# Head of a fused quantised MLP and expert layer: statistics, load order and a second low-rank bank

## The chip, the cores and the metric

The kernel runs on one core of one Trainium2 chip. The metric is the device time of one execution in microseconds (us). Engines are named as in the profile: PE is TensorE, DVE is VectorE, ACT is ScalarE, POOL is GpSimd, SP is SyncE.

## The reference

`x` is 2 x 1024 tokens of width 512. After a layer norm two branches are computed and joined:

```
xn = layernorm(x)
W  = NF4[codes] * scales (blocks of 64);  lin(x, i) = x W_i^T + (x A_i^T) B_i^T      rank 16
o  = lin((lin(xn,0) + lin(xn,1) + lin(xn,2)) / 3, 3);   x1 = xn + o
s  = x1 + down(silu(gate(x1)) * up(x1))           width 1792, same quantised lin
ratio  = mean|xn[307:]| / (mean|xn[:307]| + 1e-8)       per batch
scores = softmax([xn, ratio] @ gate_w + gate_b);  top 2 of 3 experts
j      = experts chosen for the first token of the batch, used for the whole batch
g  = silu(sum_i top_val_i * (act_j(xn w1_j + b1_j) w2_j + b2_j))
out = x + s * g
```

The three experts' activations are tanh, gelu and silu.

## The kernel before, in words

Matrix products run in float16 pairs: each operand is split into a high half (ScalarE copies it to float16) and a low half (VectorE subtracts the high half from the original), and `three` (L1251 to L1253) issues high x high, high x low and low x high into one PSUM bank. A tile is twelve such products of 512 columns.

*Head.* Tokens are 16 tiles of 128. For the first batch (tiles 0 to 7) VectorE takes the statistics (`stats`, `aggregate`), ScalarE the square root (`stds`), VectorE the reciprocal and the shift (`scales`, that is `reciprocals` and `shifts`), ScalarE the sum of absolute values of the normalised row (`absolute_raw`), VectorE then normalises in place (`normalise`). TensorE transposes a tile (`transpose`), ScalarE and VectorE copy its halves out (`token_high`, `token_low`), TensorE makes the gate's product (`router`) and the sum over partitions of the absolute sums (`strengths`). From tile 0's logits and the strengths VectorE chooses the first expert (`choose`, L860 to L877) and writes its number to `idx`. All three first-layer matrices are loaded beforehand (`load_all_w1`); with the number known, ScalarE and VectorE make the halves of the chosen one (L625, `first_w_low` L980) and TensorE starts. `busy` (L1333) issues products that nobody reads, from a buffer that VectorE has zeroed (`stack`, L793).

*Expert stage.* Four expert runs (n = 0 to 3, two per batch) of sixteen tiles each: eight of the first layer (t) and eight of the second (s). Four PSUM banks rotate. Beside them ScalarE and VectorE decode the sixteen pieces of the four attention matrices (a 4-bit table lookup written as ramps), in steps dealt out by hand to the tiles (`SLOT_STEPS`, `first_steps`). Piece p = 4 * n + k; pieces with k = 0 and k = 3 take a low-rank product from TensorE (`attn_lora`, L1288 to L1291), all in one PSUM bank, `ABA`, so each waits until VectorE has merged the one before (`amerged`). Second batch tiles are normalised, transposed and routed during n = 0 and n = 1 (`router` after tiles s of n = 1, L1272, waits for `token_low`).

Each engine works through its list in order. SyncE's list sets the order of the loads, waits included: `load_codes(p)` waits for `amerged` to reach p - 3; `load_w(j, n, w)` waits until the halves of the matrix before are made (`w_ready`), and `expert(n)` waits for the number of run n:

```
            for p in (4, 5, 6):
                load_codes(p)
            j = expert(2)
            load_w(j, 2, 0)
```

ScalarE makes the high half of the next run's first matrix (`w_high`, L597) at tile s = 2, VectorE the low half (`w_low`, L974) at s = 3.

*Main stage.* From about 231 us TensorE multiplies x1 through fourteen units of the MLP, without gaps; the change leaves it as it is but for the number of rows in the low-rank products (`unit_lora`) and one wait ahead of the first ones.

Of the kernel before, what the change touches and what calls it, by code (L numbers as in the profile page):

```python
# [23 lines left out]
P = 128  # L24
# [68 lines left out]
def build(nc, x, attn_codes, attn_scales, attn_scales_o, unit_codes, unit_scales, factors_a, factors_b, gate_w, gate_tail, gate_b, w1, b1, w2, b2,  # L93
          eye, region, m_store, a_store, b_store, out):
    ctx = ExitStack()
    with ctx:
# [55 lines left out]
        s_au = stack[:, 0:2 * D].rearrange("p (g n) -> p g n", g=2)  # L152
        s_ad = stack[:, 2 * D:2 * D + I]
        s_bu = stack[:, 2 * D + I:2 * D + 3 * I].rearrange("p (g n) -> p g n", g=2)
        s_bd = stack[:, 2 * D + 3 * I:NA + NBR]
# [48 lines left out]
        shift = sb("shift", [P, HALF], F32)  # L204
# [43 lines left out]
        shift_ready = sem("shift_ready")  # L248
# [10 lines left out]
        lora_zero = sem("lora_zero")  # L259
        stack_zero = sem("stack_zero")  # L260
# [131 lines left out]
        def _(sp):  # L392
# [53 lines left out]
            load_all_w1()  # L446
# [16 lines left out]
            for p in (4, 5, 6):  # L463
                load_codes(p)
# [11 lines left out]
            load_codes(11)  # L476
            load_scales_o(2)
            load_w(j, 3, 1)
# [46 lines left out]
        def _(gp):  # L525
# [8 lines left out]
            gp.wait_ge(lora_zero, 1)  # L534
            gp.wait_ge(stack_zero, 1)
# [5 lines left out]
            for tile, p0, store, h, first, rows in ((0, 0, b_store, 0, R * NBR, 3 * R), (0, 64, b_store, 1, R * NBR, 3 * R),  # L541
                                                    (2, 0, a_store, 0, R * NA, 3 * R), (2, 64, a_store, 0, R * NA, 3 * R),
                                                    (4, 0, a_store, 1, R * NA, 3 * R),
                                                    (1, 0, b_store, 0, B3, R), (1, 32, b_store, 0, B3, R), (1, 64, b_store, 1, B3, R),
                                                    (3, 0, a_store, 0, A3, R), (3, 32, a_store, 1, A3, R), (3, 64, a_store, 0, A3, R)):
                gp.dma_start(lora[p0:p0 + rows, tile, :], rows_of(store, h, first, rows, D)).then_inc(lora_in, 16)
            for p0, ha, hb in ((0, 0, 0), (32, 0, 1), (64, 1, 0)):
# [11 lines left out]
        def _(act):  # L559
# [11 lines left out]
            def absolute_raw(t):  # L571
                act.wait_ge(shift_ready, t // 2 + 1)
# [969 lines left out]
```

## Time and profile before

| what | us |
|---|---|
| median of three runs (lowest, highest) | 729.78 (729.42, 730.96) |
| the profiled execution | 729.98 |
| its span, first to last instruction | 728.3 |
| TensorE busy | 702.0 |
| VectorE busy | 544.0 |
| ScalarE busy | 398.7 |

A busy time is the time in which the engine had at least one instruction running, weight loads of TensorE not counted. The difference of the span to the profiled execution's time is what lies around the instructions.

### The profile page before, as it was taken

Reading aid. Unit: us, or ns where it says so; the run is one execution under the profiler, and the core shown is the slowest. Engines: PE = TensorE matmul, PEld = TensorE weight load, DVE = VectorE, ACT = ScalarE, POOL = GpSimd, SP = SyncE. Lnnn points to the kernel's source line nnn. Section 1 sums busy time; section 2 is a strip of 40 time slices with the busy share of each in tenths; the row PEclk is TensorE's granted clock in tenths of the full one; section 3 lists DMA queues with packets and bytes.
Section 4 is the critical chain, followed back from the end, with each engine's and each line's share of the span. In section 5 each row is a group of like instructions: output and inputs, shape, how many; then the busy total and the mean of one; then the engine's idle time right before and its main releaser. Section 6 shows DMA issues by size and latency. Waiting matters only on the chain.

```text
span 728.3 us, 10893 instructions
## 1 busy us (share of the span) xinstructions
PE 702.0 (96%) x3510; PEld 330.2 (45%) x3510; DVE 544.0 (75%) x949; ACT 398.7 (55%) x656; POOL 12.9 (2%) x27
## 2 busy tenths in 40 slices
PE   4899997999899999999999999999999999999996
PEld 2544453444344445455544444444444444444443
DVE  7787686778899994677786676676767668997644
ACT  4678764789857755576656464453636442421111
POOL 0014000000000000000000000000000000000000
PEclk9999998999999999999999999999999999999999
DMA  7933031442116221211211211101120335301111
GB/s 276 328 132 56 15 128 47 144 140 66 58 60 202 60 86 30 79 37 58 86 49 62 61 33 58 56 31 58 58 58 30 103 128 190 157 1 58 58 48 67
DMA packets 31605, 62.81 MB, mean 86 GB/s; under 512 B 4896, under 2 KB 5120, under 8 KB 31136
## 3 DMA queue, kind: packets, MB, share of 16 engines
q1 hardware_dynamic: 29744, 56.44, 23.7%
q0 software_dynamic: 1824, 5.91, 2.7%
q8 instruction: 19, 0.31, 0.2%
q14 instruction: 18, 0.15, 0.1%
HBM read 53.24 MB, written 9.09 MB: 86 GB/s over the span
## 4 chain that ended last, share of the span: by engine, by line
PE 86%; DVE 6%; issue 3%; ACT 3%; DMA 2%; DVEq 0%; SPq 0%; ACTq 0%
PE ps L1251 27%; PE ps L1253 27%; PE ps L1252 27%; DVE suma L935 2%; DMA codes<-in_unit_codes 1%; PE ps L1453 1%; PE ps L1333 1%; PE ps L1263 1%; ACT term L585 1%; PE ps L1305 1%; DMA reg_b<-in_w 1%; DVE reg_c L1126 1%; ACT reg_d L674 1%; DVE reg_a L832 0%; DVE stack L793 0%
## 5 line engine op out<-in xcount | busy, mean ns | idle before, releaser
L585 ACT ACTIVATE term<-codes,tbias 128x512 f32<-128x512 int32 x290 | 190.8, 715 | 11.5 <-DVE suma L935 10.0
L1251 PE MATMUL ps<-reg_b,reg_c 128*128 (+1 forms) x448 | 169.8, 379 | 0.0
L1252 PE MATMUL ps<-reg_b,reg_c 128*128 (+1 forms) x448 | 169.8, 379 | 0.0
L1253 PE MATMUL ps<-reg_b,reg_c 128*128 (+1 forms) x448 | 169.8, 379 | 0.0
L935 DVE SCALAR_TENSOR_TENSOR suma<-term,suma 128x512 f32<-128x512 f32 x174 | 119.3, 686 | 16.9 <-ACT term L585 13.4
L1152 DVE SCALAR_TENSOR_TENSOR reg_d<-ps,reg_d 128x512 f32<-128x512 f32 x56 | 38.6, 690 | 92.5 <-PE ps L1253 80.5
L735 ACT ACTIVATE reg_d<-reg_d 128x512 f16<-128x512 f32 x56 | 35.4, 631 | 112.8 <-DVE reg_d L1152 112.8
L1251 PE MATMUL ps<-reg_c,reg_d 128*128 128x512 f16 x224 | 84.9, 379 | 0.0
L1252 PE MATMUL ps<-reg_c,reg_d 128*128 128x512 f16 x224 | 84.9, 379 | 0.0
L1253 PE MATMUL ps<-reg_c,reg_d 128*128 128x512 f16 x224 | 84.9, 379 | 0.0
L731 ACT ACTIVATE reg_d<-ps 128x512 f32<-128x512 f32 x56 | 33.3, 595 | 76.4 <-PE ps L1253 76.4
L1252 PEld LDWEIGHTS ps<-reg_b,reg_c 128*128 128x128 f16 x448 | 43.8, 98 | 52.9
L1253 PEld LDWEIGHTS ps<-reg_b,reg_c 128*128 128x128 f16 x448 | 43.8, 98 | 52.9
L1251 PEld LDWEIGHTS ps<-reg_b,reg_c 128*128 128x128 f16 x448 | 43.8, 98 | 52.8
L642 ACT ACTIVATE reg_c<-suma 128x512 f32 (+1 forms) x42 | 26.3, 626 | 56.3 <-DVE suma L1053 55.9
L1251 PE MATMUL ps<-reg_a,reg_b 128*128 128x512 f16 x128 | 48.5, 379 | 1.8 <-DVE reg_b L980 1.8
L1251 PE MATMUL ps<-reg_b,reg_d 128*128 128x512 f16 x128 | 49.5, 387 | 0.0
L1252 PE MATMUL ps<-reg_b,reg_d 128*128 128x512 f16 x128 | 49.3, 386 | 0.0
L1253 PE MATMUL ps<-reg_b,reg_d 128*128 128x512 f16 x128 | 49.3, 385 | 0.0
L1253 PE MATMUL ps<-reg_a,reg_b 128*128 128x512 f16 x128 | 48.5, 379 | 0.0
L1252 PE MATMUL ps<-reg_a,reg_b 128*128 128x512 f16 x128 | 48.5, 379 | 0.0
L1157 DVE TENSOR_TENSOR reg_d<-reg_d 128x512 f16<-128x512 f32 x56 | 38.5, 687 | 11.1 <-ACT reg_d L735 11.1
(187 smaller groups left out, 894.6 us busy)
## 6 DMA issues: line engine op xcount, KB each, us to landing
codes<-in_unit_codes SPq DMA_DIRECT2D x42, 256.0 KB, 2.7
scl<-in_unit_scales SPq DMA_DIRECT2D x84, 128.0 KB, 2.9
reg_b<-in_w SPq DMA_DIRECT2D x7, 1024.0 KB, 5.6
codes<-in_attn_codes SPq DMA_DIRECT2D x16, 256.0 KB, 2.7
m_store<-reg_c POOLq DMA_DIRECT2D x2, 2048.0 KB, 8.4
reg_c<-in_w SPq DMA_DIRECT2D x4, 768.0 KB, 10.8
reg_c<-in_x SPq DMA_DIRECT2D x2, 1024.0 KB, 14.3
reg_b<-in_x SPq DMA_DIRECT2D x3, 512.0 KB, 6.0
```

What stands on the lines that cost most here:

```text
L585: nc.scalar.activation(term[:, e, :], codes_k, ACT.Relu, bias=tbias[:, ws, e:e + 1], scale=NF4_TERMS[e][0] * (WS if ws else 1.0)).then_inc ...
L642: nc.scalar.activation(units[:, col(slot, 1), 0, k * PC:(k + 1) * PC].rearrange("p a n -> p (a n)"), mine, ACT.Copy).then_inc(uhi, 1)
L674: nc.scalar.activation(hmix[:, c, 0, f, :], ps[:, g % TILE_BANKS, :], func, bias=b1t[:, slot, f:f + 1], scale=1.0 / WS).then_inc(act_ready, 1)
L731: nc.scalar.activation(sgate[:, r, :], ps[:, GATE, :], ACT.Silu, scale=1.0 / WS).then_inc(silu_done, 1)
L735: nc.scalar.activation(hffn[:, r, 0, :], h32[:, r % 2, :], ACT.Copy).then_inc(h_hi, 1)
L935: ins = vector.scalar_tensor_tensor(a, term[:, step, :], NF4_CAPS[step - 1] * factor, other, ALU.min, ALU.add)
L1126: vector.scalar_tensor_tensor(mix[:, s, :], ps[:, g % TILE_BANKS, :], coef[:, b:b + 1, 1, s], mix[:, s, :], ALU.mult, ALU.add).then_inc(ou ...
L1152: vector.scalar_tensor_tensor(h32[:, r % 2, :], ps[:, UP, :], 1.0 / WS, sgate[:, r, :], ALU.mult, ALU.mult).then_inc(h_ready32, 1)
L1157: vector.tensor_tensor(hffn[:, r, 1, :], h32[:, r % 2, :], hffn[:, r, 0, :], ALU.subtract).then_inc(h_ready, 1)
L1251: mm(dst, stationary(0), moving(0), start=first, stop=False)
L1252: mm(dst, stationary(0), moving(1), start=False, stop=False)
L1253: return mm(dst, stationary(1), moving(0), start=False, stop=last)
```

## The change

The absolute sum is taken of mean - x, without the reciprocal, so that it needs only the mean; the shares, by which the sums are weighted over the tokens, are multiplied with the reciprocals instead. All loads of the first batch of x stand first in SyncE's list, then the identity, the gate's arrays, the first-layer matrices, and the factors behind them. The low-rank factors are packed to 96 and 48 rows without rows of zeros between, so that neither `lora` nor `stack` is zeroed; the products read only these rows. The fillers read `ones`, 256 columns instead of 512, 12 and 16 of them instead of 20 and 12. The orders of ScalarE, VectorE and TensorE in the head change, `idx` is written one instruction earlier, and tile 5 is transposed behind the first expert tile instead of ahead of it. The third run's weights go ahead of codes 5 and 6, the fourth run's ahead of codes 7 and 9. The low-rank products of pieces 11 and 15 use a second bank, `ABA2`, which is also the first of the units' banks; those now wait for all sixteen pieces.

```diff
...
         ps = ctx.enter_context(nc.psum_tensor("ps", [P, 8, 512], F32))
-        ABA, UBA, GATE, UP, DOWN = 5, 6, 0, 1, 2
+        ABA, ABA2, UBA, GATE, UP, DOWN = 5, 6, 6, 0, 1, 2
         C_BANKS, X1_BANKS = (4, 5, 0, 1), (2, 3, 4, 5)
         ROUTER, STRENGTH, IDLE_BANK = 4, 128, 7
         FIRST_TOKEN_BANKS = (0, 1, 2, 3, 5, 6, 7, 5)
+
+        def aba_bank(n, k):
+            return ABA2 if n >= 2 and k else ABA
+
+        def aba_after(n, k):
+
+            users = [4 * m + j for m in range(n + 1) for j in (0, 3) if (m, j) < (n, k) and aba_bank(m, j) == aba_bank(n, k)]
+            return users[-1] + 1 if users else 0
         def token_bank(t):
             return FIRST_TOKEN_BANKS[t] if t < HALF else 6 + t % 2
...
-            load_x(0)
-            load_x(1)
+            for q in range(5):
+                load_x(q)
             sp.dma_start(ident[:, :], eye).then_inc(eye_in, 16)
-            load_x(2)
             for dst, src in ((gw[:, :, :], gate_w), (share[:, :, :], region), (gtail[:, 0, :], gate_tail.to_broadcast([P, E])),
                              (gtail[:, 1, :], gate_b.to_broadcast([P, E]))):
                 sp.dma_start(dst, src).then_inc(router_in, 16)
-            load_x(3)
-            load_x(4)
+            load_all_w1()
             sp.dma_start(factor[:, 0:FA], factors_a).then_inc(factors_in, 16)
             sp.dma_start(factor[:, FA:FA + FB], factors_b).then_inc(factors_in, 16)
...
             load_x(6)
             j = expert(0)
             load_w(j, 1, 0)
             load_b1(j, 1)
             load_w(j, 1, 1)
-            for p in (4, 5, 6):
-                load_codes(p)
+            load_codes(4)
             j = expert(2)
             load_w(j, 2, 0)
             load_b1(j, 2)
             load_w(j, 2, 1)
-            load_codes(7)
-            load_scales_o(1)
-            for p in (8, 9, 10):
-                load_codes(p)
+            load_codes(5)
+            load_codes(6)
             j = expert(3)
             load_w(j, 3, 0)
             load_b1(j, 3)
-            load_codes(11)
+            load_codes(7)
+            load_scales_o(1)
+            load_codes(8)
+            load_w(j, 3, 1)
+            for p in (9, 10, 11):
+                load_codes(p)
             load_scales_o(2)
-            load_w(j, 3, 1)
             for p in (12, 13, 14, 15):
                 load_codes(p)
...
             def rows_of(store, h, first, rows, width):
                 return store[h, :, :].rearrange("p n -> (p n)")[first:first + rows * width].rearrange("(r n) -> r n", n=width)
             A3, B3 = R * NA + 3 * R * D, R * NBR + 3 * R * D
-            for tile, p0, store, h, first, rows in ((0, 0, b_store, 0, R * NBR, 3 * R), (0, 64, b_store, 1, R * NBR, 3 * R),
-                                                    (2, 0, a_store, 0, R * NA, 3 * R), (2, 64, a_store, 0, R * NA, 3 * R),
...
-                                                    (3, 0, a_store, 0, A3, R), (3, 32, a_store, 1, A3, R), (3, 64, a_store, 0, A3, R)):
+                                                    (1, 0, b_store, 0, B3, R), (1, R, b_store, 0, B3, R), (1, 2 * R, b_store, 1, B3, R),
...
             def absolute_raw(t):
-                act.wait_ge(shift_ready, t // 2 + 1)
+                act.wait_ge(stats_ready, t + 1)
                 if t >= NTERM:
                     act.wait_ge(abs_done, t - NTERM + 1)
-                nc.scalar.activation(term[:, t % NTERM, :], token_tile(t), ACT.Abs, bias=shift[:, t:t + 1], scale=rstd[:, t:t + 1],
+                nc.scalar.activation(term[:, t % NTERM, :], token_tile(t), ACT.Abs, bias=mv[:, t, 0:1], scale=-1.0,
                                      accum_out=absum[:, t:t + 1]).then_inc(abs_done, 1)
             def token_high(t):
                 nc.scalar.activation(pr[:, t0:t1, :], lgs[:, t0:t1, :], ACT.Exp).then_inc(exp_ready, 1)
             nc.scalar.activation(warm[:, :], epst[:, :], ACT.Sqrt)
+            absolute_raw(0)
             stds(0, 2)
-            absolute_raw(0)
             absolute_raw(1)
+            absolute_raw(2)
             stds(2, 4)
+            for t in range(3, 6):
+                absolute_raw(t)
+            stds(4, 8)
             token_high(0)
-            absolute_raw(2)
-            stds(4, 6)
-            absolute_raw(3)
-            absolute_raw(4)
-            stds(6, 8)
-            for t in range(5, HALF):
-                absolute_raw(t)
+            absolute_raw(6)
+            absolute_raw(7)
             for t in range(1, 4):
                 token_high(t)
             act.wait_ge(abs_done, HALF)
...
             vector.memset(idx[:, :], 0).then_inc(setup_done, 2)
-            vector.memset(lora[:, 0:5, :], 0.0).then_inc(lora_zero, 1)
-            vector.memset(stack[:, :], 0.0).then_inc(stack_zero, 1)
...
-            def shifts(g, t0, t1):
-                vec.wait_ge(rstd_ready, g + 1)
-                vector.scalar_tensor_tensor(shift[:, t0:t1], mv[:, t0:t1, 0], -1.0, rstd[:, t0:t1], ALU.mult,
-                                            ALU.mult).then_inc(shift_ready, 1)
-
             def normalise(t):
-                vec.wait_ge(rstd_ready, t // 2 + 1 if t < HALF else HALF // 2 + 1)
+                vec.wait_ge(rstd_ready, (1, 1, 2, 2, 3, 3, 3, 3)[t] if t < HALF else 4)
                 if t < HALF:
                     vec.wait_ge(abs_done, t + 1)
                 vector.tensor_scalar(token_tile(t), token_tile(t), mv[:, t, 0:1], rstd[:, t:t + 1], ALU.subtract,
...
                 vector.tensor_tensor(one, l1, l0, ALU.is_gt)
-                vector.tensor_tensor(none, l0, l1, ALU.is_ge)
-                vector.tensor_tensor(low, l0, l1, ALU.min)
                 link(vector.tensor_tensor(high, l0, l1, ALU.max))
                 link(vector.tensor_scalar(over, l2, high, 2.0, ALU.is_gt, ALU.mult))
-                link(vector.tensor_tensor(over, over, one, ALU.max))
-                vector.tensor_scalar(idx[:, 2 * b:2 * b + 1], over, float(E - 1), None, ALU.min).then_inc(idx_ready, 1)
+                vector.tensor_tensor(idx[:, 2 * b:2 * b + 1], over, one, ALU.max).then_inc(idx_ready, 1)
+                vector.tensor_tensor(over, over, one, ALU.max)
+                vector.tensor_tensor(none, l0, l1, ALU.is_ge)
+                link(vector.tensor_tensor(low, l0, l1, ALU.min))
             def choose_second(b):
...
-            def scales(g):
-                reciprocals(g, 2 * g, 2 * g + 2)
-                shifts(g, 2 * g, 2 * g + 2)
-
             stats(0)
             stats(1)
             aggregate(0, 2)
             stats(2)
-            scales(0)
             stats(3)
             aggregate(2, 4)
+            reciprocals(0, 0, 2)
+            stats(4)
             normalise(0)
-            stats(4)
-            scales(1)
             stats(5)
             aggregate(4, 6)
+            reciprocals(1, 2, 4)
             normalise(1)
             stats(6)
-            scales(2)
             stats(7)
             aggregate(6, 8)
+            normalise(2)
+            normalise(3)
             vec.wait_ge(router_in, 16 * 4)
             vector.tensor_scalar(gw6[:, :, 0:E], gw[:, :, :], WS, None, ALU.mult).then_inc(gw_ready, 1)
             vec.wait_ge(gw_ready, 1)
             vector.scalar_tensor_tensor(gw6[:, :, E:2 * E], gw[:, :, :], WS, gw6[:, :, 0:E], ALU.mult,
                                         ALU.subtract).then_inc(gw_ready, 1)
+            reciprocals(2, 4, 8)
+            vec.wait_ge(rstd_ready, 3)
+            link(vector.tensor_tensor(share[:, 0:HALF, :], share[:, 0:HALF, :],
+                                      rstd[:, 0:HALF].unsqueeze(2).to_broadcast([P, HALF, 2]), ALU.mult))
             token_low(0)
-            scales(3)
-            normalise(2)
+            normalise(4)
+            normalise(5)
             first_logits(0)
-            for t in range(3, 7):
-                normalise(t)
             abs_sums(0)
             vec.wait_ge(eye_in, 16)
             vector.tensor_scalar(ident64[:, :], ident[:, :], WS, None, ALU.mult).then_inc(ident_ready, 1)
+            token_low(1)
             choose(0)
-            for t in range(1, 4):
-                token_low(t)
+            token_low(2)
+            token_low(3)
             vec.wait_ge(idx_ready, 1)
             j = vec.value_load(idx[0:1, 0:1], min_val=0, max_val=E - 1)
             for k in range(KT):
                 first_w_low(j, k)
+            normalise(6)
             normalise(7)
             choose_second(0)
             token_low(4)
-            token_low(5)
             def factor_low(i):
...
                 pe.wait_ge(xt_lo, HALF)
-                if n or k:
-                    pe.wait_ge(amerged, 4 * n + (1 if k else 0))
+                if aba_after(n, k):
+                    pe.wait_ge(amerged, aba_after(n, k))
                 rows = slice(n * P, (n + 1) * P)
                 if k == 0:
-                    mm(ps[:, ABA, :], lora[:, 0, rows], lora[:, 2, :], start=True, stop=False)
-                    mm(ps[:, ABA, :], lora[:, 0, rows], lora[:, 4, :], start=False, stop=True).then_inc(aba_ps, 1)
+                    mm(ps[:, aba_bank(n, k), :], lora[0:6 * R, 0, rows], lora[0:6 * R, 2, :], start=True, stop=False)
+                    mm(ps[:, aba_bank(n, k), :], lora[0:3 * R, 0, rows], lora[0:3 * R, 4, :], start=False, stop=True).then_inc(aba_ps, 1)
                 else:
-                    mm(ps[:, ABA, :], lora[:, 3, rows], lora[:, 1, :], start=True, stop=True).then_inc(aba_ps, 1)
+                    mm(ps[:, aba_bank(n, k), :], lora[0:3 * R, 3, rows], lora[0:3 * R, 1, :], start=True, stop=True).then_inc(aba_ps, 1)
             def unit_lora(u, pieces, spread=False):
...
                         pe.wait_ge(stack_in, 16 * 6)
+                        pe.wait_ge(amerged, ATTN)
                         pe.wait_ge(usum, 3 * u + k + 2)
...
+            idle = ones[:, :].bitcast(F16)
+
             def busy(n):
                 for _ in range(n):
-                    mm(ps[:, IDLE_BANK, :], stack[:, 0:P], stack[:, 0:D], start=True, stop=True)
-
-            pe.wait_ge(stack_zero, 1)
-            busy(20)
+                    mm(ps[:, IDLE_BANK, 0:2 * P], idle[:, 0:P], idle, start=True, stop=True)
+
+            pe.wait_ge(setup_done, 2)
+            busy(12)
             transpose(0)
             transpose(1)
+            transpose(2)
+            transpose(3)
             pe.wait_ge(gw_ready, 2)
             router(0)
-            for t in range(2, 6):
-                transpose(t)
             strengths(0)
-            busy(12)
+            transpose(4)
+            busy(16)
             for n in range(2 * B):
...
                     first_loras(g)
-                    if n == 0 and t in (0, 1):
-                        transpose(6 + t)
+                    if n == 0 and t == 0:
+                        transpose(5)
+                        transpose(6)
+                    if n == 0 and t == 1:
+                        transpose(7)
```

## Rows read from the trace of the kernel before

**Rows 1.** Page, part 1: busy time (share of the span) and instructions of TensorE.
```profile
PE 702.0 (96%) x3510; PEld 330.2 (45%) x3510; DVE 544.0 (75%) x949; ACT 398.7 (55%) x656; POOL 12.9 (2%) x27
```

**Rows 2.** Timeline of VectorE, head: start, duration, engine, line, operation.
```profile
3.51 2.94 DVE L793 MEMSET stack<- 128x3456 uint32 x1 [0.67 <-issue]
6.36 1.23 DVE L805 BATCH_NORM_STATS2 bst<-reg_b 128x6 f32<-128x512 f32 x2
...
18.80 1.92 DVE L826 TENSOR_SCALAR reg_b<-reg_b,mv,rstd 128x512 f32<-128x512 f32 x4
...
22.19 0.16 DVE L863 TENSOR_SCALAR ratio<-ps 128x1 f32<-128x1 f32 x1 [1.05 <-PE ps L1278]
...
23.83 0.14 DVE L877 TENSOR_SCALAR idx<-rk 1x1 int32<-1x1 f32 x1
23.90 1.86 DVE L832 TENSOR_TENSOR reg_a<-ps,reg_a 128x512 f16<-128x512 f32 x3
25.71 2.50 DVE L980 SCALAR_TENSOR_TENSOR reg_b<-reg_c,reg_b 128x512 f16<-128x512 f16 x4
```

**Rows 3.** Timeline of ScalarE, head.
```profile
24.93 2.19 ACT L625 ACTIVATE reg_b<-reg_c 128x512 f16 x4 [3.78 <-DVE idx L877]
...
31.83 1.33 ACT L585 ACTIVATE term<-codes,tbias 128x512 f32<-128x512 int32 x2
```

**Rows 4.** Timeline of TensorE: first expert's first, a transpose, fifth tile's first.
```profile
26.55 0.38 PE L1251 MATMUL ps<-reg_a,reg_b 128*128 128x512 f16 x1 [1.78 <-DVE reg_b L980]
...
29.14 0.60 PE L1263 MATMUL ps<-ident,reg_b 128*128 128x128 f32 x4
...
38.39 0.38 PE L1251 MATMUL ps<-reg_a,reg_b 128*128 128x512 f16 x1
```

**Rows 5.** DMA issues at 0.88, 2.26 and 26.01 us: KB each, us to landing.
```profile
reg_b<-in_x SPq DMA_DIRECT2D x1, 256.0 KB, 3.8
...
reg_b<-in_x SPq DMA_DIRECT2D x1, 512.0 KB, 5.2
...
codes<-in_attn_codes SPq DMA_DIRECT2D x1, 256.0 KB, 5.6
```

**Rows 6.** Windows: length, busy time of engines, granted clock, DMA share, GB/s.
```profile
6.00:9.00 3.00, 2.40 (x6) 0.87 (x7) 2.96 (x9) 0.62 (x2) 0.00 (x0) 1.00 0.55 149
...
25.50:27.75 2.25, 1.20 (x6) 0.60 (x7) 2.25 (x5) 2.25 (x6) 0.00 (x0) 1.00 0.57 180
...
14.40:18.40 4.00, 0.35 (x9) 0.29 (x9) 2.74 (x12) 4.00 (x12) 0.00 (x0) 0.99 1.05 396
18.40:21.90 3.50, 3.50 (x17) 3.20 (x18) 2.61 (x9) 2.75 (x7) 0.00 (x0) 0.53 1.08 411
...
118.60:124.30 5.70, 5.65 (x22) 2.20 (x23) 2.45 (x4) 1.48 (x3) 0.00 (x0) 0.52 0.10 26
```

**Rows 7.** Timeline of VectorE, second batch's choice of its first expert.
```profile
88.54 0.14 DVE L877 TENSOR_SCALAR idx<-rk 1x1 int32<-1x1 f32 x1
```

**Rows 8.** Timeline of SyncE's DMA queue, 60 to 130 us.
```profile
72.77 29.13 SPq L403 DMA_DIRECT2D codes<-in_attn_codes  x3
102.66 0.39 SPq L432 DMA_DIRECT2D reg_b<-in_w  x1
```

**Rows 9.** Timeline of ScalarE and VectorE around 110 us, with releasers.
```profile
108.15 1.91 ACT L597 ACTIVATE reg_b<-reg_b 128x2048 f16<-128x2048 f32 x1 [4.92 <-DMA reg_b<-in_w]
...
111.19 0.69 DVE L832 TENSOR_TENSOR reg_a<-ps,reg_a 128x512 f16<-128x512 f32 x1 [4.53 <-ACT reg_a L580]
```

**Rows 10.** Timeline of TensorE around 115 us.
```profile
111.94 0.35 PE L1272 MATMUL ps<-gw,reg_a 128*128 128x6 f16 x8 [1.41 <-DVE reg_a L832]
...
118.65 0.38 PE L1272 MATMUL ps<-gw,reg_a 128*128 128x6 f16 x8 [3.75 <-DVE reg_a L832]
```

**Rows 11.** Timelines of TensorE and VectorE, fourth expert.
```profile
187.16 0.38 PE L1288 MATMUL ps<-reg_f 128*128 128x512 f16 x1 [2.09 <-DVE reg_e L967]
...
191.67 0.69 DVE L1074 TENSOR_TENSOR reg_d<-act,reg_d 128x512 f16<-128x512 f32 x1 [1.87 <-ACT reg_d L674]
```

More of the change, by code:

```diff
@@ L151, in build @@
         stack = sb("stack", [P, NA + NBR], F16)
[L152 to L155, printed above, removed]
+        s_au = stack[0:3 * R, 0:2 * D].rearrange("p (g n) -> p g n", g=2)
+        s_ad = stack[0:3 * R, 2 * D:2 * D + I]
+        s_bu = stack[0:3 * R, 2 * D + I:2 * D + 3 * I].rearrange("p (g n) -> p g n", g=2)
+        s_bd = stack[0:3 * R, 2 * D + 3 * I:NA + NBR]
         codes = sb("codes", [P, 4, PC], I32)
@@ L247, in build @@
         w_in = [sem(f"w{w + 1}_in") for w in range(2)]
-        shift_ready = sem("shift_ready")
         first_w_in = [sem(f"first_w_in{k}") for k in range(KT)]
@@ L258, in build @@
         lora_in = sem("lora_in")
-        lora_zero = sem("lora_zero")
-        stack_zero = sem("stack_zero")
         pre_ps = sem("pre_ps")
@@ L533, in _ @@
             gp.wait_ge(factors_stored, 16 * 4)
-            gp.wait_ge(lora_zero, 1)
-            gp.wait_ge(stack_zero, 1)
             def rows_of(store, h, first, rows, width):
@@ L540, in _ @@
             A3, B3 = R * NA + 3 * R * D, R * NBR + 3 * R * D
-            for tile, p0, store, h, first, rows in ((0, 0, b_store, 0, R * NBR, 3 * R), (0, 64, b_store, 1, R * NBR, 3 * R),
-                                                    (2, 0, a_store, 0, R * NA, 3 * R), (2, 64, a_store, 0, R * NA, 3 * R),
+            for tile, p0, store, h, first, rows in ((0, 0, b_store, 0, R * NBR, 3 * R), (0, 3 * R, b_store, 1, R * NBR, 3 * R),
+                                                    (2, 0, a_store, 0, R * NA, 3 * R), (2, 3 * R, a_store, 0, R * NA, 3 * R),
                                                     (4, 0, a_store, 1, R * NA, 3 * R),
-                                                    (1, 0, b_store, 0, B3, R), (1, 32, b_store, 0, B3, R), (1, 64, b_store, 1, B3, R),
-                                                    (3, 0, a_store, 0, A3, R), (3, 32, a_store, 1, A3, R), (3, 64, a_store, 0, A3, R)):
+                                                    (1, 0, b_store, 0, B3, R), (1, R, b_store, 0, B3, R), (1, 2 * R, b_store, 1, B3, R),
+                                                    (3, 0, a_store, 0, A3, R), (3, R, a_store, 1, A3, R), (3, 2 * R, a_store, 0, A3, R)):
                 gp.dma_start(lora[p0:p0 + rows, tile, :], rows_of(store, h, first, rows, D)).then_inc(lora_in, 16)
-            for p0, ha, hb in ((0, 0, 0), (32, 0, 1), (64, 1, 0)):
+            for p0, ha, hb in ((0, 0, 0), (R, 0, 1), (2 * R, 1, 0)):
                 gp.dma_start(stack[p0:p0 + R, 0:NA], rows_of(a_store, ha, 0, R, NA)).then_inc(stack_in, 16)
@@ L627, in _ @@
             token_high(4)
-            token_high(5)
             def factor_high(i):
@@ L675, in _ @@
                                                  bias=b1t[:, slot, f:f + 1], scale=1.0 / WS).then_inc(act_ready, 1)
-                            if n == 0 and t in (1, 2):
+                            if n == 0 and t in (0, 1, 2):
                                 token_high(5 + t)
@@ L966, in attn_step @@
                         vec.wait_ge(aba_ps, 2 * n + (1 if k == 0 else 2))
-                        vector.scalar_tensor_tensor(target, ps[:, ABA, :], 1.0 / (AS * BS), target, ALU.mult,
+                        vector.scalar_tensor_tensor(target, ps[:, aba_bank(n, k), :], 1.0 / (AS * BS), target, ALU.mult,
                                                     ALU.add).then_inc(amerged, 1)
@@ L1075, in _ @@
                                          ALU.subtract).then_inc(hmix_ready, 1)
-                    if n == 0 and t in (1, 2):
+                    if n == 0 and t in (0, 1, 2):
                         token_low(5 + t)
@@ L1109, in _ @@
                         coefficients(0)
-                        reciprocals(HALF // 2, HALF, NST)
+                        reciprocals(3, HALF, NST)
                     if n == 0:
```

2 lines of the change are left out of this document (removed).

## The prediction

> **What bounds the kernel now.** I read the page's busy times first: TensorE is busy for 702.0 of the 728.3 us [rows 1], so this change, which takes no matmul of weight away, can win only its idle time and what it loses at the lower clock. The chain of waits then says where: the head, a stop near 115 us, a stop near 187 us, and the tail, which the change does not touch. The timelines of those three places carry the argument.
>
> In the head VectorE is busy with memsets until about 6.4 us and only then takes the first statistics [rows 2], although the first tile of x had landed at 0.88 + 3.8 = 4.7 us [rows 5]. From there VectorE is the chain: its list runs nearly without a gap to the index of the first expert, 23.83 us [rows 2]; ScalarE waits for just that index [rows 3], and TensorE's first product of the expert follows 26.55 - 23.83 = 2.72 us behind it [rows 4]. The weights were there before; the index was late.
>
> Near 115 us SyncE is the cause. It holds the third expert's weights behind three code loads, of which the last waits for a buffer, and so issues them at 102.66 us [rows 8], although the index for them was written at 88.54 [rows 7]. ScalarE then stands 4.92 us before the weights, VectorE 4.53 us before ScalarE [rows 9], and TensorE 1.41 and 3.75 us before VectorE [rows 10], after which it runs at the lower clock until about 124.3 [rows 6].
>
> Near 187 us a low-rank product waits 2.09 us for VectorE to empty its bank [rows 11].
>
> **The change, part by part.** *The head.* The two memsets go, and x is first in the queue. VectorE can start at 4.7. The second pair of tiles took 5.2 us to land from its issue, and is now issued about half a microsecond sooner, so lands near 6.9; VectorE gets there at about 6.3 and I charge 0.5 us. From there it must do, up to the index: eight statistics at 1.23/2 = 0.61 (4.9), six normalisations at 1.92/4 = 0.48 (2.9), two low halves at 1.86/3 = 0.62 (1.2), and about 28 small instructions (aggregates, reciprocals, the gate's two halves, the scaling of the shares, the first logits, the choice) at (23.83 - 22.19)/10 = 0.16 (4.6) [rows 2]. The shifts are gone, and three of the choice's small instructions now stand behind the index; both are in that count. Sum 4.7 + 0.5 + 4.9 + 2.9 + 1.2 + 4.6 = 18.8 us for the index, 5.0 sooner. Absolute sums from the mean cost ScalarE the same pass; they no longer wait for the reciprocal, and the price, one scaling of the shares, is one of the 28. Router and strength product are not late: TensorE has little else by then.
>
> Behind the index stand two low halves instead of three, 1.2 us, so ScalarE's 1.1 us (24.93 - 23.83) to the first weight pass still sets the pace, and the first product comes at 18.8 + 2.72 = 21.5 instead of 26.55. From this go three deductions. First, one more token tile is transposed behind the first expert's start: at most the 0.60 us of that row [rows 4], overlapped 0.45. Second, the clock. The fillers shrink to 12 and 16 products of half the columns. The trace shows TensorE falling to the lower of its levels, 1.2 GHz (0.53 mean), from 18.4 to 21.9, after four microseconds in which it was busy for 0.35 us; it came back after 3.5 us of back-to-back transposes, and near 119 us after 5.7 us of products [rows 6]. In the new order continuous work (a transpose, the fillers, the expert) begins about 4.5 us ahead of the first product. The expert thus runs low for 0 to 1.2 us, which costs half of that: 0.3.
>
> The Trainium skill ("TensorE: Matmul & The Clock Gate", Part 4: PE-mode transpose) says that a transpose does not count as work towards the full clock. The rise at 21.9 behind nothing but transposes speaks against it here [rows 6]; by the page only the fillers would count, one transpose later, and the loss would be about 0.8 us instead of 0.3.
>
> Third, what is late next: DMA. Before the fifth tile TensorE needs the last of the batch's transposed halves, and ScalarE does that behind the first code steps. The codes landed at 26.01 + 5.6 = 31.6 us [rows 5], the step began at 31.83 [rows 3], and tile five began at 38.39 [rows 4], 6.6 us later at most. The bytes ahead of the codes don't change. Only the queue's idle shares can close: 0.45 of 6 to 9 us (1.35) and 0.43 of 25.5 to 27.75 (0.97) [rows 6]. So the codes land at 31.6 - 2.3 = 29.3 at the best that these rows show, and tile five would begin at 29.3 + 6.6 = 35.9 if all 6.6 were needed: 2.5 us gained. Without that limit it gains 5.0 - 0.45 - 0.3 = 4.25. Those are the bounds; ScalarE waited for TensorE for part of the 6.6, so I take a value nearer to the upper one, **3.6 us**. The first expert's bias row rides in the same queue and falls in the same bounds.
>
> *Weights ahead of codes.* Codes five and six of the list go behind the third expert's two loads. The index comes 14 us ahead of the old issue, a load takes about 5.5 (102.66 to 108.15), so ScalarE finds the weights when it gets to them. VectorE's 4.53 us of idle time vanish, and with it all but 0.6 of TensorE's 1.41 + 3.75 = 5.16: the last token's low half stays behind the 2.3 us weight pass on VectorE. With no long stop the clock need not fall: 5.65 us of work at 0.52 [rows 6] cost 5.65 x 0.48 = 2.7. Gain 4.5 + 2.7 = **7.2 us**; bounds 4.5 (the clock falls all the same) and 7.9 (no stop left). Moved past: codes seven and eight now stand behind the fourth expert's first matrix, codes nine to eleven behind its second, both held until VectorE has halved the matrix before. That is two tiles into the third expert's first layer; the ninth codes are first used eight tiles later, at 29.14 - 26.55 = 2.6 us each [rows 4], which covers it. If that cover were gone, each microsecond of it would stop ScalarE's in-order list, and TensorE with it.
>
> *The second bank.* The 2.09 us wait at 187 goes. VectorE, next in turn, idled 1.87 us for the tile that this wait delayed [rows 11] and then has no slack of that size, so **1.9 us**; bounds 0 and 2.1. The low-rank products of the units now also wait for all sixteen pieces. The product of the two halves, which follows at once, has that same wait before, so it costs nothing.
>
> *Nothing expected:* products over 96 and 48 rows instead of 128. No row has fewer rows; bounds are no gain and the 0.38 us of such a product [rows 11], a few times, hidden in a stream; I take none. GpSimd loses two waits but still waits for the factors, which come later.
>
> **Sum.** 3.6 + 7.2 + 1.9 = 12.7 us. The profiled execution took 729.98 us (span 728.3 and 1.7 around it): 717.3. The median of the runs shown is 0.2 lower, so **717.1 us**.
>
> **Rivals.** (1) *DMA keeps the head:* x and the weights share one queue with the same bytes, and the codes land only as much sooner as the smaller idle share gives, 1.0 us: the head gains 1.2, the sum is 10.3, 719.5 us. For it: the queue is full from 18.4 to 21.9 (share 1.08); against: 0.55 from 6 to 9 [rows 6]. Chance 0.17. (2) *VectorE takes the place of the bank and of the weights:* its idle time ahead of 191.67 is nearly the last it has there [rows 11], and the routers' waits near 115 stay long enough for the clock to fall: 3.6 + 4.5 + 0 = 8.1, 721.7 us. Chance 0.09. (3) *All upper bounds:* 4.25 + 7.9 + 2.1 = 14.3, 715.5, or 714 if the landing of the second pair costs nothing and the head's list is shorter than counted. Chance 0.15. (4) *The cold start, and the other side:* if neither short fillers nor transposes raise the clock, the expert begins at 1.2 GHz. Rising 5.7 us into it, as at 119 us, it costs 2.8 instead of 0.3, 719.6 us, chance 0.08; the kernel becomes slower than before only if TensorE stays low for more than 2 x 12.7 = 25 us, through five of the first expert's sixteen tiles at 2 x 2.6. No stretch of the trace comes near; chance 0.03. The page's rule on transposes alone stands between: 717.6 us, chance 0.05, as the rise at 21.9 is against it.
>
> **How the numbers follow.** My forecast has the rest, 0.43, with a range of its own from 715.5 to 718.7. Eight times in ten: below 713.8 I leave 0.05, and above 721.0 the larger part of (2) and the slow end of (4), 0.12. A difference of 0.2% (1.5 us) is about what the measurement can tell from none. Only (4)'s last case is slower, 0.03; no change would need two of the three parts to fail whole, 0.02; faster 0.95.
>
> **What would show it.** Head: first statistics below 5 us, index near 18.8, first product near 21.5, granted clock 1 soon after; a wait for the transposed half ahead of tile five is DMA's share. At 115: the weights' issue close behind the second index, no ScalarE wait for them, a granted clock of 1 throughout. At 187: no wait at that product, and VectorE's idle ahead of the sixth tile's half gone. I am wrong if TensorE is idle by more than about 24 us before the first product, or if stops of equal length turn up later on the same engine.

## The result, and the profile after

The changed kernel takes 727.56 us (median of 7 runs, 726.16 to 728.02) against 730.36 us (729.42 to 734.06) of the kernel before beside it: ratio 0.9955, interval 0.9939 to 0.9972. It is faster by about 3 us where 12.7 us were forecast, and the time lies above the forecast range. The profiled execution took 726.19 us, span 724.5, 3.8 less than before.

The page's first part, as [rows 1]: TensorE has four instructions less and is busy longer.

```profile
PE 703.3 (97%) x3506; PEld 326.7 (45%) x3506; DVE 539.4 (74%) x943; ACT 398.2 (55%) x655; POOL 12.9 (2%) x27
```

Timelines of the head after, VectorE, then ScalarE (as [rows 2, 3]), and of the second batch's index (as [rows 7]):

```profile
4.39 0.69 DVE L801 BATCH_NORM_STATS2 bst<-reg_b 128x6 f32<-128x512 f32 x1 [2.93 <-DMA reg_b<-in_x]
...
18.69 0.15 DVE L865 TENSOR_TENSOR idx<-rk 1x1 int32<-1x1 f32 x1
...
86.79 0.15 DVE L865 TENSOR_TENSOR idx<-rk 1x1 int32<-1x1 f32 x1
```

```profile
19.81 2.19 ACT L624 ACTIVATE reg_b<-reg_c 128x512 f16 x4 [2.76 <-DVE idx L865]
...
30.28 1.33 ACT L585 ACTIVATE term<-codes,tbias 128x512 f32<-128x512 int32 x2 [1.29 <-DMA codes<-in_attn_codes]
```

SyncE's queue after, as [rows 8]: the third expert's weights leave 0.9 us behind the index (86.79).

```profile
87.69 0.38 SPq L436 DMA_DIRECT2D reg_b<-in_w  x1
```

TensorE's timeline after: the last fillers, the expert's first product and tile five (as [rows 4]), the third expert's routers ([rows 10]), low-rank products of the attention ([rows 11]) and of two units.

```profile
17.50 1.91 PE L1327 MATMUL ps<-ones 128*128 128x256 f16 x16
21.43 0.58 PE L1242 MATMUL ps<-reg_a,reg_b 128*128 128x512 f16 x1 [2.02 <-DVE reg_b L971]
...
36.75 0.38 PE L1242 MATMUL ps<-reg_a,reg_b 128*128 128x512 f16 x1 [1.23 <-ACT reg_d L672]
...
112.61 0.36 PE L1263 MATMUL ps<-gw,reg_a 128*128 128x6 f16 x8 [0.53 <-DVE reg_a L823]
...
177.12 0.38 PE L1279 MATMUL ps<-reg_f 96*128 96x512 f16 x1
177.43 0.39 PE L1280 MATMUL ps<-reg_f 48*128 48x512 f16 x1
177.75 0.39 PE L1242 MATMUL ps<-reg_a,reg_b 128*128 128x512 f16 x1
...
195.99 0.39 PE L1282 MATMUL ps<-reg_f 48*128 48x512 f16 x1
...
379.16 0.38 PE L1244 MATMUL ps<-reg_b,reg_c 128*128 x1
379.47 0.62 PE L1297 MATMUL ps<-stack 48*128 x8
380.02 0.39 PE L1242 MATMUL ps<-reg_c,reg_d 128*128 128x512 f16 x1
...
588.64 0.39 PE L1300 MATMUL ps<-stack 48*128 48x512 f16 x1
```

Windows after, as [rows 6]: length, busy time of the engines, granted clock, DMA share, GB/s.

```profile
21.40:24.80 3.40, 3.37 (x9) 1.17 (x10) 3.26 (x11) 1.08 (x3) 0.00 (x0) 0.51 1.00 409
112.00:119.00 7.00, 6.47 (x37) 2.93 (x37) 5.12 (x9) 2.32 (x4) 0.00 (x0) 1.00 0.37 115
```

And the same places of the stream in the kernel before, TensorE's timeline:

```profile
205.71 0.38 PE L1291 MATMUL ps<-reg_f 128*128 128x512 f16 x1
...
231.87 0.39 PE L1251 MATMUL ps<-reg_a,reg_f 128*128 128x512 f16 x1 [0.68 <-DVE reg_f L1134]
...
385.89 0.38 PE L1253 MATMUL ps<-reg_b,reg_c 128*128 x1
386.10 0.61 PE L1305 MATMUL ps<-stack 128*128 x8
386.55 0.38 PE L1251 MATMUL ps<-reg_c,reg_d 128*128 128x512 f16 x1
...
592.54 0.38 PE L1308 MATMUL ps<-stack 128*128 128x512 f16 x1
```

Read the lead, the start before minus the start after of the same product. It is 26.55 - 21.43 = 5.12 us at the first product, 1.64 at tile five, 205.71 - 195.99 = 9.72 in the fourth expert. The stops of [rows 10, 11] are gone but for 0.53 us. In the stretch behind, TensorE stops only once in the kernel before, 0.68 us at 231.87, and not at all in the changed one, which should add to the lead. Still it falls: 592.54 - 588.64 = 3.9. The units' low-rank products show where. Before, the eight of 386.10 start 0.21 behind their forerunner and the next product 0.45 later. After, it is 0.31 and 0.55. Each passage from a product over 128 or 96 rows to one over 48, and each one back, takes 0.31 or 0.32 from start to start instead of 0.217; from 128 to 96 rows it is 0.22 (176.90 to 177.12). Call a low-rank product, or a row of them, between two full products a visit: there are 31 in the units and 8 in the attention, so 39 x 2 x 0.10 = 7.8 us. The lead gives nearly the same: behind the stop it falls from 9.56 (232.53 - 222.97) to 3.9 over 27 visits, 0.21 each, 8.2 for 39. A kernel that stops near 231.87 anyway loses somewhat less, as part of the passages' time ahead of it goes into that stop.

TensorE's weight loads show what changes with the 0.10. First after, then before:

```profile
378.95 0.10 PEld L1244 LDWEIGHTS ps<-reg_b,reg_c 128*128 128x128 f16 x1
379.47 0.44 PEld L1297 LDWEIGHTS ps<-stack 48*128 48x128 f16 x8 [0.42 <-issue]
380.02 0.10 PEld L1242 LDWEIGHTS ps<-reg_c,reg_d 128*128 128x128 f16 x1
380.03 0.10 PEld L1243 LDWEIGHTS ps<-reg_c,reg_d 128*128 128x128 f16 x1
```

```profile
385.67 0.10 PEld L1253 LDWEIGHTS ps<-reg_b,reg_c 128*128 128x128 f16 x1
385.89 0.65 PEld L1305 LDWEIGHTS ps<-stack 128*128 128x128 f16 x8
386.50 0.10 PEld L1251 LDWEIGHTS ps<-reg_c,reg_d 128*128 128x128 f16 x1
```

Before, the load for the product of 386.10 starts at 385.89, beside the product ahead of it. After, it starts only at 379.47, with its own product, and so does the first 128-row load behind (380.02). A load takes 0.10, as long as the gap that opens. That it is the load's own time which stands in the stream is argued from these equal lengths; the trace only shows that the load no longer starts ahead, and not what holds it back.

### The profile page after: what moved, and what is told of

It reads as the page before. It is cut to its first block, busy times and chain, and to the rows that moved or that the text cites. A ratio compares the mean times of both kernels' runs of the same rounds, so it can differ in the third digit from the quotient of the medians.

```text
span 724.5 us, 10881 instructions
## 1 busy us (share of the span) xinstructions
PE 703.3 (97%) x3506; PEld 326.7 (45%) x3506; DVE 539.4 (74%) x943; ACT 398.2 (55%) x655; POOL 12.9 (2%) x27
## 4 chain that ended last, share of the span: by engine, by line
PE 93%; DVE 3%; issue 1%; DMA 1%; ACT 1%; SPq 0%; ACTq 0%; DVEq 0%
PE ps L1242 29%; PE ps L1243 29%; PE ps L1244 29%; PE ps L1408 2%; PE ps L1297 1%; PE ps L1451 1%; DMA ident<-in_eye 1%; DVE suma L926 1%; PE ps L1300 1%; PE ps L1254 1%; DVE reg_c L1117 1%; PE ps L1327 0%; DVE reg_a L823 0%; SPq L401 0%; ACT reg_d L672 0%
## 5 line engine op out<-in xcount | busy, mean ns | idle before, releaser
L1242 PE MATMUL ps<-reg_a,reg_b 128*128 128x512 f16 x128 | 49.2, 384 | 3.2 <-DVE reg_b L971 2.0
L1243 PE MATMUL ps<-reg_a,reg_b 128*128 128x512 f16 x128 | 49.2, 385 | 0.0
L1244 PE MATMUL ps<-reg_a,reg_b 128*128 128x512 f16 x128 | 49.0, 383 | 0.0
L1242 PE MATMUL ps<-reg_b,reg_d 128*128 128x512 f16 x128 | 48.6, 379 | 0.0
L1244 PE MATMUL ps<-reg_b,reg_d 128*128 128x512 f16 x128 | 48.5, 379 | 0.0
L1243 PE MATMUL ps<-reg_b,reg_d 128*128 128x512 f16 x128 | 48.5, 379 | 0.0
```

The lines of the kernel that those rows point to most:

```text
L1242: mm(dst, stationary(0), moving(0), start=first, stop=False)
L1243: mm(dst, stationary(0), moving(1), start=False, stop=False)
L1244: return mm(dst, stationary(1), moving(0), start=False, stop=last)
```

## The experiments

Theory A is that the passages between 48 and more rows take back 7.8 us. Its rivals, and the theories on the head, stand in the expectations.

**All 128 rows.** The changed kernel, with the unused rows zeroed by GpSimd, which is idle then, from 0.95 to 9.0 us.

```diff
+            nc.gpsimd.memset(lora[:, 0:5, :], 0.0).then_inc(pool_zero, 1)
+            nc.gpsimd.memset(stack[:, :], 0.0).then_inc(pool_zero, 1)
...
-    mm(ps[...], lora[0:3 * R, 0, rows], lora[0:3 * R, 4, :], ...)
+    mm(ps[...], lora[0:128, 0, rows], lora[0:128, 4, :], ...)
-        s_au = stack[0:3 * R, 0:2 * D]...
+        s_au = stack[0:128, 0:2 * D]...
```

> The changed kernel with its low-rank products read over all 128 rows again, the rows behind the packed ones zeroed by GpSimd at the start. Theory A: each passage between a product of 128 or 96 rows and one of 48 rows opens 0.10 us on TensorE; 31 visits to the units' products and 8 to the attention pieces' make 39 x 2 x 0.10 = 7.8 us, so 727.6 - 7.8 = 719.8 us. Theory B: the main stage lost its lead for another reason (contents of the buffers, VectorE, the end): 727.5 us.

Measured 720.65 us (719.27 to 720.74); ratio 0.9857, interval 0.9834 to 0.9880. That is 6.9 us below the changed kernel: A holds, and its rival (theory B), by which the rows don't matter, falls.

**96 rows everywhere.** As above, with 96 in place of 128.

> As the run before, but 96 rows in all low-rank products. Theory A with the edge only between 48 and more rows (the first product of the pieces, over 96 rows, followed a 128-row one without a gap): 719.8 us, and start-to-start 0.22 us at the products. Theory A with an edge for any number short of 128: 727.6 us. Theory B: 727.5 us.

719.18 us (718.44 to 719.59); ratio 0.9845, interval 0.9824 to 0.9866. Its TensorE timeline at the same place has the old distances (0.22 and 0.45):

```profile
374.29 0.38 PE L1248 MATMUL ps<-reg_b,reg_c 128*128 x1
374.51 0.61 PE L1301 MATMUL ps<-stack 96*128 x8
374.96 0.38 PE L1246 MATMUL ps<-reg_c,reg_d 128*128 128x512 f16 x1
```

So 96 rows cost nothing against 128. The 1.5 us between the two versions are not the rows: in the profiles the version with 128 begins tile five 0.73 later (36.54 against 35.81) and then runs at the lower clock (0.50 from 37.0 to 40.3); its lag is 2.42 at 67.96 and still 2.3 at the last units' product.

**64 rows in place of 48**, 96 where it was 96.

> As the first run, but 64 rows where the changed kernel has 48 (96 stay 96). Theory A, if half of the rows or fewer make the edge: 727.6 us, 0.31 us into and out of the products. If only a number that is no multiple of 32 makes it: 719.8 us. Theory B: 727.5 us.

727.31 us (726.19 to 727.72); ratio 0.9947, interval 0.9928 to 0.9966: the loss is back, as with 48 rows. TensorE's timeline:

```profile
380.36 0.38 PE L1248 MATMUL ps<-reg_b,reg_c 128*128 x1
380.67 0.62 PE L1301 MATMUL ps<-stack 64*128 x8
381.22 0.39 PE L1246 MATMUL ps<-reg_c,reg_d 128*128 128x512 f16 x1
```

So of the sizes tried 48 and 64 pay the passage, 96 and 128 don't.

**The kernel before with 96 and 48 rows**: the factors packed as in the change and the products over these rows; memsets, orders and the single bank are kept.

```diff
-        s_au = stack[:, 0:2 * D]...
+        s_au = stack[0:48, 0:2 * D]...
...
-    mm(ps[:, ABA, :], lora[:, 0, rows], lora[:, 4, :], ...)
+    mm(ps[:, ABA, :], lora[0:48, 0, rows], lora[0:48, 4, :], ...)
```

> The kernel before with one part of the change alone: factors packed and products over 96 and 48 rows; its memsets, its order and its single bank stay. Theory A: 730.4 + 7.8 = 738.2 us, less whatever of the 8 edges in the expert stage falls into waits. Theory B: 730.4 us.

738.15 us (737.21 to 739.18) against 730.75; ratio 1.0104, interval 1.0079 to 1.0128. This one part of the change, alone, costs 7.4 us. (The stop at 231.87, absent here, hides part of it.)

**The head: 32 fillers instead of 16**, on the version with 96 rows, as are the next three.

```diff
-            busy(16)
+            busy(32)
```

> The changed kernel with 96 rows in its low-rank products (run e2_rows96, 719.2 us), and 32 fillers instead of 16 ahead of the first expert, so that TensorE is not idle from 19.4 to 21.4. Theory C, the clock is what keeps the head from its 3.6 us: no stretch at 1.2 GHz behind the first product, and up to 1.7 us (half of 3.4) sooner wherever the clock fell: 717.5 us. Theory D, the landing of the first codes sets the fifth tile whatever the clock: the wait ahead of tile five grows by what the clock gives: 719.0 us.

720.51 us (719.22 to 721.83); ratio 0.9871, interval 0.9846 to 0.9897: no gain. The stop ahead of the first product shrank from 2.02 to 0.27, and the stop ahead of tile five, for VectorE's low half, grew from 2.02 to 2.94. But the version with 96 rows had kept its clock at 1.00 here, so this pair does not test the clock. First ScalarE's first code step (its timeline) and tile five (TensorE's) of the version with 96 rows, then TensorE's timeline with 32 fillers:

```profile
29.34 1.33 ACT L589 ACTIVATE term<-codes,tbias 128x512 f32<-128x512 int32 x2 [1.49 <-DMA codes<-in_attn_codes]
35.81 0.38 PE L1246 MATMUL ps<-reg_a,reg_b 128*128 128x512 f16 x1 [2.02 <-DVE reg_a L827]
```

```profile
22.17 0.38 PE L1246 MATMUL ps<-reg_a,reg_b 128*128 128x512 f16 x1 [0.27 <-DVE reg_b L975]
...
37.52 0.38 PE L1246 MATMUL ps<-reg_a,reg_b 128*128 128x512 f16 x1 [2.94 <-DVE reg_a L827]
```

The changed kernel tests it. Its clock fell in the first products, and yet its tile five follows the code step by the same 36.75 - 30.28 = 6.47 us as here (35.81 - 29.34). In all seven profiled executions in which ScalarE waits for these codes (the changed kernel, 128, 96 and 64 rows, 32 fillers, the old queue, one bank) the step begins between 29.34 and 31.49, tile five 6.47 or 6.48 behind it, whether the clock of the first products had fallen (three of them) or not (four). So the codes, with ScalarE's and VectorE's work behind them, set tile five, which comes between 35.81 and 37.97. The lower clock costs nothing there: it only takes from the stop that follows.

**The first codes ahead of the last two loads of x.**

```diff
+            sp.wait_ge(setup_done, 2)
+            load_codes(0)
             load_x(5)
             load_x(6)
...
-            for p in range(4):
+            for p in range(1, 4):
```

> Run e2_rows96 with the first piece's codes (256 KB) put ahead of the second batch of x in SyncE's list. Theory D: ScalarE's 1.3 us wait for these codes goes, and the fifth tile comes as much sooner: 717.9 us. Theory C: 719.2 us, as the codes were not what set it.

718.71 us (718.12 to 719.05); ratio 0.9847, interval 0.9826 to 0.9867: 0.5 us, less than can be told from none. The codes are no longer waited for, but in its profiled execution the clock is down in the first products (windows, as above). TensorE now reaches tile five without a stop, at 35.40, 0.41 sooner than with 96 rows alone:

```profile
20.00:24.00 4.00, 2.56 (x7) 1.01 (x8) 3.79 (x8) 2.49 (x5) 0.00 (x0) 0.69 1.03 423
```

**Both.**

> Both edits together. Theory D: with the codes there, the clock is next: 719.2 - 1.3 - up to 1.7 = 716.2 to 717.9 us. Theory C: 717.5 us, the same as the fillers alone.

718.39 us (717.81 to 718.74); ratio 0.9838, interval 0.9817 to 0.9859. With the clock at 1.00 and the codes there, tile five comes at 36.02, no sooner. ScalarE now waits 1.92 us for the first expert's bias row, which lands behind the codes that were moved ahead of it, and takes the code step behind that, at 29.53; and TensorE stops for VectorE (ScalarE's timeline, then TensorE's):

```profile
27.90 0.69 ACT L676 ACTIVATE act<-ps,b1t 128x512 f32<-128x512 f32 x1 [1.92 <-DMA b1t<-in_b]
...
36.02 0.38 PE L1248 MATMUL ps<-reg_a,reg_b 128*128 128x512 f16 x1 [1.73 <-DVE reg_a L829]
```

VectorE's timeline names a second reason. ScalarE's part was ready at 34.13, and VectorE was in two statistics of the second batch:

```profile
33.40 1.28 DVE L807 BATCH_NORM_STATS2 bst<-reg_c 128x6 f32<-128x512 f32 x2
34.59 0.67 DVE L1071 TENSOR_TENSOR reg_d<-act,reg_d 128x512 f16<-128x512 f32 x1
35.19 0.68 DVE L829 TENSOR_TENSOR reg_a<-ps,reg_a 128x512 f16<-128x512 f32 x1
```

So moving the codes alone does not bring the head's missing gain: the codes, the bias row and VectorE's order stand one behind the other, and taking one away hands its time to the next.

**The statistics behind that low half**, on the version with both.

```diff
-                    if n == 0 and t in (1, 2, 3):
-                        stats(HALF + 2 * t - 2)
-                        stats(HALF + 2 * t - 1)
+                    if n == 0 and t in (2, 3):
+                        for s in range(0 if t == 2 else 4, 2 * t):
+                            stats(HALF + s)
```

> The version with 96 rows, the first codes ahead of the last two loads of x, and 32 fillers (718.4 us), with one thing moved: VectorE takes the two statistics of the second batch that stood ahead of the last token's low half behind it. There TensorE still stopped 1.73 us for that low half, and VectorE was in those statistics for 1.28 us while ScalarE's part was ready. If VectorE's order sets the fifth tile: the low half comes about 1.1 us sooner, the stop shrinks to about 0.6 us, and the kernel takes 717.3 us. If something else stands right behind it (ScalarE's weight pass, the statistics four in a row), the stop only moves: 718.4 us.

717.57 us (717.07 to 718.03); ratio 0.9813, interval 0.9787 to 0.9839, the fastest of all, though the intervals of this version and the one before it overlap. VectorE's low half came 1.12 us sooner (34.07), TensorE's tile five 1.11, and that lead stays to the end. About 0.3 of it is not the edit's: the first product came 0.30 sooner (21.57), the code step 0.24 (29.29). From that step to tile five it is 5.62 us instead of 6.49, so VectorE's order is worth about 0.9:

```profile
34.91 0.38 PE L1248 MATMUL ps<-reg_a,reg_b 128*128 128x512 f16 x1 [0.92 <-DVE reg_a L829]
```

**The old queue order of codes and weights**, on the version with 96 rows.

```diff
-            load_codes(4)
+            for p in (4, 5, 6):
+                load_codes(p)
             j = expert(2)
...
```

> Run e2_rows96 with the queue order of the kernel before for codes 4 to 11 and the third and fourth expert's weights. If the forecast's term for this part was sized rightly: 719.2 + 7.2 = 726.4 us, with ScalarE waiting about 5 us for the weights, TensorE about 5 us for the low halves, and the lower clock behind it. If the shorter head had taken part of it: 723.7 us or less (4.5 us).

726.40 us (723.93 to 727.88); ratio 0.9953, interval 0.9934 to 0.9971: 7.2 us more by the medians, the term of the forecast. In the profiles it is less: the version with 96 rows leads by 1.28 at tile five (37.09 - 35.81) and by 7.50 behind the stops (150.68 - 143.18), so 6.2, as the lower clock lasted shorter here (0.51 from 117.4 to 120.9, 1.00 behind) than in [rows 6]. The two stops are those of [rows 10], to the hundredth:

```profile
110.64 0.35 PE L1266 MATMUL ps<-gw,reg_a 128*128 128x6 f16 x8 [1.41 <-DVE reg_a L826]
117.35 0.36 PE L1266 MATMUL ps<-gw,reg_a 128*128 128x6 f16 x8 [3.75 <-DVE reg_a L826]
```

**One bank**, on the version with 96 rows.

```diff
-            return ABA2 if n >= 2 and k else ABA
+            return ABA
...
-                        pe.wait_ge(amerged, ATTN)
```

> The changed kernel with 96 rows everywhere, but with the single low-rank bank and its old order of waits. By the forecast's term the second bank is worth 1.9 us, so 719.2 + 1.9 = 721.1 us, with a wait of about 2 us at a low-rank product of the attention on TensorE near 175 us. By the rival, VectorE was the pace there and the bank hid nothing: 719.2 us, the wait is there but TensorE stops as long elsewhere without it.

722.96 us (722.33 to 728.18); ratio 0.9911, interval 0.9885 to 0.9936: 3.8 us more by the medians, twice the term, with a wide spread. The wait of [rows 11] is back in its size, and here the clock falls behind it, so that the products from 178.11 to 181.10 start 0.42 or 0.43 apart instead of 0.217 (TensorE's timeline, then windows):

```profile
177.73 0.58 PE L1283 MATMUL ps<-reg_f 96*128 96x512 f16 x1 [2.08 <-DVE reg_e L962]
178.11 0.63 PE L1284 MATMUL ps<-reg_f 96*128 96x512 f16 x1
178.54 0.63 PE L1246 MATMUL ps<-reg_a,reg_b 128*128 128x512 f16 x1
```

```profile
178.00:182.00 4.00, 4.00 (x13) 1.46 (x12) 2.17 (x4) 0.79 (x2) 0.00 (x0) 0.61 0.47 131
```

**The old head.** The kernel before with two edits alone, the weights ahead of the codes and the second bank.

> The kernel before, its own head with the memsets, the old queue order of x and all 128 rows kept, with two edits alone: the third expert's weights ahead of the codes, and the second bank. By the forecast's terms 730.4 - 7.2 - 1.9 = 721.3 us. The new head's net worth is then the distance to the 719.2 us of the version with 96 rows: 2.1 us if the two terms come out. If the head is worth the 3.6 us of the forecast, this kernel takes 722.8 us, and one of the other two terms was too large; if the head is worth the 1.6 us by which tile five came sooner, 720.8 us.

720.85 us (720.43 to 721.24) against 731.08; ratio 0.9858, interval 0.9841 to 0.9875. In the profiles it lags the kernel before by 0.38 at tile five (38.77 - 38.39), leads by 6.82 behind the weights (152.96 - 146.14) and by 9.08 at the low-rank product of [rows 11] (187.16 - 178.08): the weights are worth 7.20 and the bank 2.26, forecast 7.2 and 1.9. The new head is then worth the distance to the version with 96 rows, 1.7 us by the medians, about 1 by the ratios and 2.8 by the spans (719.6 - 716.8), not 3.6. This distance moves with the landing of the codes.

## Why the prediction was wrong

**The failed step** is *Nothing expected: products over 96 and 48 rows instead of 128*. Its bounds were no gain and a small gain; a loss was left out, without a reason that excluded one. In its place stand 39 visits x 0.20 = 7.8 us, shown alone by the kernel before with 48 rows (+7.4), and undone by rows alone (-6.9 at 128, -8.4 at 96). It is 7 to 8 of the 10.5 us by which the forecast missed; the head is 2.0 more. (The profiled executions alone show 3.8 of the 12.7 us: the missing 8.9 are these two, less about 1 us that the other terms and the vanished stop at 231.87 brought.) What could have been read: in the kernel before TensorE's products follow at 0.217 with a 0.10 load each, which only works because the load runs ahead, and an edit that changes the shape of the stationary operand can change just that.

The Trainium skill ("TensorE: Matmul & The Clock Gate", Part 3: Packing small matmuls) says that a weight load is pulled ahead of running products when it goes to other row groups or to the background buffer, and ("Why this matters for your kernels") that a product over 32 rows takes as long as one over 128. The second agrees for the product itself: the 96-row and the 48-row one have the same 0.38 or 0.39 us here. On the first, the rows show loads running ahead at 128 and 96 rows (at 96 the load starts at 374.30, its product at 374.51), and one that does not at each passage to or from 48 and 64 (at 64 the load starts at 380.66, its product at 380.67), for 0.10 us. Why the border lies between 64 and 96, no run shows.

**The head** was mis-sized, 3.6 forecast and 1.64 measured at tile five. VectorE's list was right: first statistics 4.39 (below 5), index 18.69 (18.8), first product 21.43 (21.5). What was mis-sized is the landing of the codes. The prediction let them land 2.3 us sooner at the best and tile five follow by 6.6 at the most, which gave its lower bound of 2.5, and it took a value nearer to the upper one. Measured, the code step began 1.55 sooner (31.83 - 30.28), and the distance behind it was needed whole (6.47), so the gain is 1.64, below the bound. The mechanism of rival (1), DMA keeps the head, had 1.0 and 1.2 for this, nearer than the forecast; it was not the whole, as moving the codes alone won 0.5, with the bias row and VectorE's order behind them. That 6.6 came so near 6.47 is luck: in the kernel before ScalarE did not wait for the codes (31.83 has no stop in [rows 3]), nor TensorE at tile five ([rows 4]), so 6.6 joined two events of which neither held the other.

The deduction for the clock also missed: 0.3 was forecast, and the first products lost 1.7, half of the 3.4 us at 0.51 (its lower level, 1.2 GHz). The step took the work ahead of the expert as continuous, but the sixteen fillers ended at 19.41 and TensorE stood 2.02 us for the weights. At tile five this cost nothing, as the equal 6.47 us at either clock show.

**The weights** came out: lead 1.36 at 102.98 and 8.32 at 144.64, so 7.0 with some of the passages already taken off, 7.20 in the old head, and 7.2 when undone (6.2 in the profiles). One stop of 0.53 is left (0.6 forecast), the clock stays at 1.00, nothing stops for the codes moved behind. **The second bank** came out in the changed kernel, lead 7.9 ahead and 10.04 at 177.12, so 2.1 against 1.9 (2.26 in the old head, just above the bound of 2.1). In the version with 96 rows it is worth 3.8 by the medians, outside the bounds, since in the profiled execution the clock falls there behind the same stop.

The sign, faster by more than 0.2%, came out; the size did not, and no rival had the cause of the main loss.

## What to carry to other kernels

A product over fewer rows is not free in a stream of full ones just because it takes no longer itself: measure start to start across both of its borders, and pad to a size that doesn't pay (here 96) where the rows can be zeroed by an idle engine. An edit with a price of nothing needs a reason against a loss, not only against a gain, and its count: 0.10 us twice in 39 places outweighed two well-read terms. Where several stops end close together, as here the codes, the bias row and VectorE's order ahead of tile five, the gain of removing one is bounded by the next. A distance between two events is a term of a sum only if one of them waited for the other.

## What the runs showed of the hardware

The passage: 0.10 us, the length of one weight load, at each change between products over 48 or 64 rows and those over 96 or 128; eight 48-row products in a row pay it once in and once out.

The landing: the same loads in the same order brought the first codes between 29.34 and 31.49 us in seven profiled executions, and tile five moved with them. Differences of 1 or 2 us between two versions of this head are within that.

The clock behind a stop of one length is not one thing. Behind 2.08 or 2.09 us at the attention's low-rank product it stayed up in the kernel before (starts 0.21 or 0.22 apart from 187.16 on) and fell to 0.61 with one bank. Ahead of the first product, behind the same fillers and 2.00 or 2.02 us of stop, it fell in the changed kernel and in the version with the codes first, and stayed at 1.00 in the version with 96 rows:

```profile
20.00:24.00 4.00, 2.63 (x13) 1.28 (x14) 3.78 (x8) 2.43 (x5) 0.00 (x0) 1.00 1.02 423
```

Where it falls, TensorE's stream loses 1.7 us (3.4 at half speed). That reaches the end where no stop follows, as behind tile five with 128 rows (lag 0.73, then 2.42), and not where one does, as ahead of tile five. Which of the two happens the runs here don't tell ahead of time.
